# Graph attention with GpSimd's work given to VectorE and ScalarE, four mask buffers, and the last four tiles of a half bank by bank

**Profile.** The page is one execution under the profiler, slowest core; times in us unless marked ns, Lnnn a source line. Parts: engine busy times, 40 slices in busy tenths (PEclk is TensorE's granted clock), DMA queues, the critical chain, the costliest instruction groups (busy, mean ns, idle before and its releaser), DMA issues. The chain is left out here.

```text
span 2994.4 us, 35039 instructions
## 1 busy us (share of the span) xinstructions
PE 1958.0 (65%) x12099; PEld 1188.5 (40%) x12112; DVE 1803.4 (60%) x3891; ACT 1089.9 (36%) x1276; POOL 492.1 (16%) x298
## 2 busy tenths in 40 slices
PE   3948777778372688988489964363727250197948
PEld 2627677668131334444244443242414120043423
DVE  4538888888455778873021169999999626300142
ACT  1426555656253234543132142544534211310030
POOL 0045666663100021110000000000000004100000
PEclk9979888889696899998799987686959575598958
DMA  5600000000302300000321122010000022301001
GB/s 189 224 29 22 21 21 21 21 21 11 113 25 104 133 25 22 18 22 18 103 85 65 45 46 43 4 22 4 20 3 21 4 106 92 115 1 56 1 0 57
DMA packets 94856, 146.31 MB, mean 49 GB/s; under 512 B 28936, under 2 KB 58504, under 8 KB 91016
## 3 DMA queue, kind: packets, MB, share of 16 engines
q1 hardware_dynamic: 83056, 130.65, 13.1%
q0 software_dynamic: 7232, 12.59, 2.0%
q10 hardware_dynamic: 4448, 1.57, 0.2%
HBM read 89.61 MB, written 55.18 MB: 48 GB/s over the span
## 5 line engine op out<-in xcount | busy, mean ns | idle before, releaser
L566 PE MATMUL acc<-VB,A 128*128 x2048 | 419.7, 269 | 149.6 <-DVE off L549 113.8
L566 PE MATMUL acc<-VB,off 128*128 x2048 | 416.6, 270 | 0.0
L505 ACT ACTIVATE A<-A,d_step 128x1024 bf16<-128x1024 f32 x256 | 277.6, 1160 | 198.8 <-DVE A L547 198.0
L1234 PE MATMUL xo_ps_s<-xs,yT_hi_s 128*128 128x512 f16 x1024 | 315.0, 390 | 7.4 <-ACT xo_s L1309 5.2
L566 PEld LDWEIGHTS acc<-VB,A 128*128 128x128 bf16 x2048 | 219.9, 107 | 183.4 <-issue 158.9
L549 DVE TENSOR_TENSOR off<-AT,A 128x2048 bf16<-128x2048 bf16 x128 | 273.6, 2138 | 4.4
L547 DVE TENSOR_TENSOR A<-A,AT 128x2048 bf16<-128x2048 bf16 x128 | 206.2, 1611 | 106.8 <-PE acc L566 63.3
L1225 PE MATMUL ytr_s<-id_s,y_hi_s 128*128 128x128 f16 x512 | 45.2, 259 | 320.1 <-ACT y_hi_s L1293 320.1
L566 PEld LDWEIGHTS acc<-VB,off 128*128 128x128 bf16 x2048 | 216.8, 106 | 7.1
L1062 PE MATMUL o_ps_l<-g_hi,M 128*128 128x512 f16 x256 | 98.0, 383 | 166.8 <-ACTq L1071 166.8
L1234 PE MATMUL xo_ps_s<-xs,yT_lo_s 128*128 128x512 f16 x512 | 198.6, 388 | 0.0
(11 more groups left out here) (400 smaller groups left out, 3868.2 us busy)
## 6 DMA issues: line engine op xcount, KB each, us to landing
adj_rows<-in_adj SPq DMA_DIRECT2D x16, 1024.0 KB, 5.5
adj<-adj_rows SPq DMA_DIRECT2D x16, 512.0 KB, 2.9
A<-s_rows SPq DMA_DIRECT2D x8, 1024.0 KB, 7.2
sym_rows<-adj SPq DMA_DIRECT2D x16, 512.0 KB, 4.3
enc<-num SPq DMA_DIRECT2D x16, 260.0 KB, 4.8
enc_in<-enc SPq DMA_DIRECT2D x16, 260.0 KB, 2.7
A<-in_x SPq DMA_DIRECT2D x1, 4096.0 KB, 16.4
xs<-in_x SPq DMA_DIRECT2D x1, 4096.0 KB, 16.4
```

The source lines that it names most:

```text
L505: nc.scalar.activation(step[:, k % 2, e, :], s_bc[:, b, half * HALF:(half + 1) * HALF], ACT.Sigmoid, bias=keep["d_step"][:, bass.ds(h * NT ...
L566: last = nc.tensor.matmul(acc[j][:, g, :], side[:, k, e, bass.ts(j, P)], VB[:, h % 2, 4 * i + 2 * k + e, g].rearrange("p k c -> p (k c)"), ...
L1234: last = nc.tensor.matmul(o_ps[:], a[:, k, :], x[:, k, :], start=(k == 0 and s == 0), stop=(k == NT - 1 and s == 2))
```

**Starting point.**

| what | value |
|---|---|
| time, median of 3 runs | 2990.66 us (2981.99 to 2996.29) |
| profiled execution, its own time | 2996.14 us |
| its span | 2994.4 us |
| mean granted TensorE clock, whole span | 0.829 |
| attention stage, 180 to 760 us: VectorE busy | 476.4 us (256 operations) |
| ScalarE busy | 324.0 us |
| GpSimd busy | 351.7 us |
| granted TensorE clock in the stage | 0.86 |
| products of the stage (L566) | 4,096, starting from 201.5 to 747.0 us |
| idle before them, put on VectorE's L549 | 113.8 us |
| L549, one operation, least / median / most | 1.224 / 1.227 / 4.903 us |

**Reference program.**

```python
def _L0_gnn_ref(x, adj, W, a1, a2, ...):
    Wh = jnp.einsum('nf,hfd->hnd', x, W)
    e_src = jnp.einsum('hnd,hd->hn', Wh, a1)
    e_dst = jnp.einsum('hnd,hd->hn', Wh, a2)
    e = jax.nn.leaky_relu(e_src[:, :, None] + e_dst[:, None, :], ALPHA)
    e = jnp.where(adj[None] > 0, e, NEG)
    att = jax.nn.softmax(e, axis=-1)
    h = jnp.einsum('hnm,hmd->hnd', att, Wh)
    h = jax.nn.elu(h)
    ...
h = jnp.maximum(_layernorm(x, axis=-1), 0.0)
x = x + _L0_gnn_ref(h, adj, ...)
...
```

**Patch.** GpSimd has no work in the attention any more. VectorE scales Wh, forms the remainders of the split and sums the parts; ScalarE makes two of the three casts to bf16 and applies the row's factors while it takes the results out of PSUM, now in two instructions per bank instead of one. The sum of a half is one reduction over six numbers, cut into four pieces that stand between the mask operations of the next half. `on` and `off` have four buffers; `acc_sb` and `num` have one instead of two. TensorE's loop over groups of four tiles is written out, and the last group of a half goes bank by bank.

```diff
-    PAIRS = NT // 2
+    PAIRS, SLOTS = NT // 2, 4
...
+        on = keep["spare"][:, 2 * N // D:4 * N // D, :].rearrange("p t d -> p (t d)").bitcast(BF16).rearrange(
+            "p (a b n) -> p a b n", a=SLOTS, b=2)
+        off = m.sb("off", [P, SLOTS, 2, HALF], BF16)
+        step = m.sb("step", [P, 2, 2, HALF], BF16)
...
-        @block.gpsimd
-        def _(pool):
...
         @block.scalar
...
             def take_out(h, half):
                 u = 2 * h + half
-                act.wait_ge(num_ready, u + 1)
+                act.wait_ge(num_ready, 4 * u + 8)
                 for j in range(NB):
-                    act.wait_ge(acc_done, 4 * NB * u + 4 * NB + j + 1)
-                    nc.scalar.activation(acc_sb[:, half, j].rearrange("p g k c -> p (g k c)"),
-                                         acc[j][:].rearrange("p g c -> p (g c)"), ACT.Copy).then_inc(acc_ev, 1)
+                    act.wait_ge(acc_done, 4 * NB * u + 5 * NB + j + 1)
+                    for g, name in enumerate(("a_hi", "a_lo")):
+                        nc.scalar.activation(acc_sb[:, j, :, g, :].rearrange("p c k -> p k c"),
+                                             acc[j][:, g, :].rearrange("p (k c) -> p k c", k=3), ACT.Copy,
+                                             scale=keep[name][:, half * NB + j, bass.ds(h, 1)]).then_inc(acc_ev, 1)
+
+            def part(h, b, k):
+
+                if k:
+                    act.wait_ge(v_rest, h + 1)
+                else:
+                    act.wait_ge(v_scaled, 4 * h + 4)
+                if not (isinstance(h, int) and h < 2):
+                    act.wait_ge(acc_done, 2 * NB + 8 * NB * (h - 1))
+                nc.scalar.activation(VB[:, b, :, :, k, :], V[:], ACT.Copy).then_inc(v_ready, 1)
 
             def head(h, b, last=False):
                 for half in range(2):
                     for k in range(2, PAIRS):
                         steps(h, b, half, k)
+                        if not last and (half, k) in ((0, 5), (1, 5)):
+                            part(h + 1, 1 - b, half)
...
         @block.vector
...
+            def scaled(h, g):
+                if not (isinstance(h, int) and h == 0) and g == 0:
+                    dve.wait_ge(v_ready, 3 * h)
+                col = keep[("b_hi", "b_lo")[g]][:, :, bass.ds(h, 1)]
+                nc.vector.tensor_tensor(V[:, :, g, 0:E], keep["Wh"][:, :, bass.ds(h * E, E)],
+                                        col.to_broadcast([P, NT, E]), ALU.mult).then_inc(v_scaled, 1)
+                nc.vector.tensor_copy(V[:, :, g, E:C], col).then_inc(v_scaled, 1)
+
+            def rest(h, b, k):
+                dve.wait_ge(v_ready, 3 * h + k + 1)
+                if k == 0:
+                    nc.vector.tensor_tensor(V[:], V[:], VB[:, b, :, :, 0, :], ALU.subtract).then_inc(v_rest, 1)
+                else:
+                    nc.vector.tensor_tensor(VB[:, b, :, :, 2, :], V[:], VB[:, b, :, :, 1, :], ALU.subtract).then_inc(v_ready, 1)
+
+            def add_up(h, half, quarter):
+
+                tiles = slice(NB // 4 * quarter, NB // 4 * (quarter + 1))
+                if quarter == 0:
+                    dve.wait_ge(acc_ev, 2 * NB * (2 * h + half) + 4 * NB)
+                    dve.wait_ge(enc_out[1 - half], 16 * (h + half) + 16)
+                nc.vector.tensor_reduce(num[:, tiles], acc_sb[:, tiles].rearrange("p j c g k -> p j c (g k)"), AX.X,
+                                        ALU.add).then_inc(num_ready, 1)
+
+            def head(h, b, first=False, last=False):
                 for half in range(2):
                     for k in range(PAIRS):
...
-                        nc.vector.tensor_tensor(on[:, k % 2], step[:, k % 2], near, ALU.mult).then_inc(on_done, 1)
+                        nc.vector.tensor_tensor(on[:, k % SLOTS], step[:, k % 2], near, ALU.mult).then_inc(on_done, 1)
                         dve.wait_ge(on_done, q + 3)
-                        nc.vector.tensor_tensor(off[:, k % 2], near, on[:, k % 2], ALU.subtract).then_inc(off_ready, 1)
+                        nc.vector.tensor_tensor(off[:, k % SLOTS], near, on[:, k % SLOTS], ALU.subtract).then_inc(off_ready, 1)
+                        if not last:
+                            if half == 0 and k < 2:
+                                scaled(h + 1, k)
+                            if (half, k) == (0, 7):
+                                rest(h + 1, 1 - b, 0)
+                            if (half, k) == (1, 7):
+                                rest(h + 1, 1 - b, 1)
+                        if half == 1 and 3 <= k < 7:
+                            add_up(h, 0, k - 3)
+                        if half == 0 and 3 <= k < 7 and not first:
+                            add_up(h - 1, 1, k - 3)
...
+            def last_four(h, half):
+
+                i = PAIRS // 2 - 1
+                pe.wait_ge(off_ready, (2 * h + half) * PAIRS + 2 * i + 2)
+                for j in range(NB):
+                    for k in range(2):
+                        for e in range(2):
+                            for g in range(2):
+                                done = product(h, i, j, k, e, g, False, k == 1 and e == 1 and g == 1)
+                                if (j, k, e, g) == (NB - 1, 0, 1, 1):
+                                    done.then_inc(pair_used, 1)
+                    done.then_inc(acc_done, 1)
+
             with pe.Fori(0, H) as h:
                 pe.wait_ge(v_ready, 3 * h + 3)
                 for half in range(2):
-                    four_tiles(h, half, 0, True)
-                    with pe.Fori(1, PAIRS // 2) as i:
-                        four_tiles(h, half, i, False)
+                    for i in range(PAIRS // 2 - 1):
+                        four_tiles(h, half, i)
+                    last_four(h, half)
```

More of the change, by code:

```diff
@@ L398, in attention @@
         s_bc = keep["spare"][:, 0:2 * N // D, :].rearrange("p t d -> p (t d)").rearrange("p (b n) -> p b n", b=2)
-        step, on = (keep["spare"][:, k:k + N // D, :].rearrange("p t d -> p (t d)").bitcast(BF16).rearrange(
-            "p (a b n) -> p a b n", a=2, b=2) for k in (2 * N // D, 3 * N // D))
-        off = m.sb("off", [P, 2, 2, HALF], BF16)
+        on = keep["spare"][:, 2 * N // D:4 * N // D, :].rearrange("p t d -> p (t d)").bitcast(BF16).rearrange(
+            "p (a b n) -> p a b n", a=SLOTS, b=2)
+        off = m.sb("off", [P, SLOTS, 2, HALF], BF16)
+        step = m.sb("step", [P, 2, 2, HALF], BF16)
         V = m.sb("V", [P, NT, 2, C])
         VB = m.sb("VB", [P, 2, NT, 2, 3, C], BF16)
-        acc_sb = m.sb("acc_sb", [P, 2, NB, 2, 3, C])
-        num = m.sb("num", [P, 2, NB, C])
+        acc_sb = m.sb("acc_sb", [P, NB, C, 2, 3])
+        num = m.sb("num", [P, NB, C])
         acc = [m.ps(f"acc{j}", [P, 2, 3 * C]) for j in range(NB)]
-        names = "step_ready on_done off_ready pair_used v_own v_ready acc_done acc_ev sum_own num_ready".split()
-        (step_ready, on_done, off_ready, pair_used, v_own, v_ready, acc_done, acc_ev, sum_own,
+        names = "step_ready on_done off_ready pair_used v_scaled v_rest v_ready acc_done acc_ev num_ready".split()
+        (step_ready, on_done, off_ready, pair_used, v_scaled, v_rest, v_ready, acc_done, acc_ev,
          num_ready) = (sem(n) for n in names)
@@ L412, in attention @@
         enc_out = [sem("enc_out0"), sem("enc_out1")]
-        act_passed, pool_passed = sem("act_passed"), sem("pool_passed")
+        act_passed = sem("act_passed")
         block = m.block()
@@ L421, in send @@
                 for half in range(2):
-                    sp.wait_ge(num_ready, 2 * h + half + 3)
-                    sp.dma_start(enc_v[half, h], num[:, half]).then_inc(enc_out[half], 16)
+                    sp.wait_ge(num_ready, 4 * (2 * h + half) + 12)
+                    sp.dma_start(enc_v[half, h], num[:]).then_inc(enc_out[half], 16)
             for b in range(2):
@@ L494, in _ @@
         @block.scalar
         def _(act):
-            act.sem_inc(acc_ev, NB)
+            act.sem_inc(acc_ev, 2 * NB)
             def steps(h, b, half, k):
@@ L524, in head @@
                     take_out(h, half)
+            part(0, 0, 0)
             for k in range(2):
                 steps(0, 0, 0, k)
+            part(0, 0, 1)
             with act.Fori(0, H // 2 - 1) as i:
@@ L536, in _ @@
             dve.sem_inc(on_done, 2)
-            with dve.Fori(0, H) as h:
+            dve.sem_inc(num_ready, 8)
+            def scaled(h, g):
[19 more added lines that the diff above has]
+            def head(h, b, first=False, last=False):
                 for half in range(2):
@@ L546, in _, with product, four_tiles @@
                             dve.wait_ge(acc_done, NB * ((2 * h + half) * (PAIRS // 2) + k // 2 + 1))
-                        nc.vector.tensor_tensor(on[:, k % 2], step[:, k % 2], near, ALU.mult).then_inc(on_done, 1)
+                        nc.vector.tensor_tensor(on[:, k % SLOTS], step[:, k % 2], near, ALU.mult).then_inc(on_done, 1)
                         dve.wait_ge(on_done, q + 3)
```

(29 more changed lines are left out.)

**Effect.** New time over old: 0.967, so faster.

The kernel takes 2889.77 us (median of 4 runs, 2887.47 to 2891.55) where the kernel before took 2987.73 us (4 runs, 2981.99 to 2996.29): a ratio of 0.967, with a 95% interval of 0.964 to 0.970. It is 98 us faster; 2,905 was predicted, in a range of 2,875 to 2,945.

What follows compares the result with a forecast made beforehand. VectorE was taken to bound the attention stage at 54 us a head, 57 to 58 with waits; about 460 us for the products and some 5 us less at the start save about 85 us, giving 2,905 us (2,875 to 2,945).

Steps and rivals of the forecast that it cites:

- The main cause: Attention stage: VectorE's mask operations take 2.14 and 1.61 us instead of 1.22 because GpSimd disturbs them; 166 us excess goes.
- The price of the moved work: VectorE in attention: scaling, remainders and reductions add 14.5 us a head, 116 us in all; its total falls to 430 us.
- close to bounding the stage: VectorE bounds the attention stage at 54 us a head, against 44 for TensorE and 48 for ScalarE.
- the take-outs: ScalarE's 256 smaller take-outs in the attention take 0.25 us each, 64 us of its about 382 us.
- room for waits: With waits the attention takes 57 to 58 us a head where there were 68, about 460 us for the products.
- start and end: Attention's start: some 5 us less, since TensorE waits there for GpSimd's chain; nothing was counted for the end.
- The step that failed: Attention: four mask buffers and the last four tiles bank by bank let engines overlap; ScalarE tied 5.5 us per last group.
- The way to the other side: If GpSimd does not cause the slow mask operations: VectorE 596 us, attention 50 us longer, kernel 3,040 us; slower 0.04.

**Why the prediction was right, and where it missed.**

- **The main cause is that GpSimd no longer blocks VectorE.** The step said: the mask operations are longer than 1.22 us only because GpSimd works beside them, 166 us in all, and the change takes this away. Measured, their sum fell by 167.2 us, from 479.8 to 312.6 us. Moving the work, with neither other part, took the kernel from 2993.77 to 2928.11 us; four buffers per mask then made it 2890.75 us. Three more runs show cause and effect: with GpSimd's work left out of the old kernel and the instructions of the other engines as they were, the products' stretch fell from 545 to 394 us; with GpSimd's work kept and both other parts of the change added, the kernel took 2991.22 us, as before (2993.77 us); with useless GpSimd work added to the changed kernel, the stretch rose from 454 to 528 us. TensorE's granted clock rose with the change, from 0.88 to 0.94 in the stretch, but is not the cause: with the work moved alone it was 0.89 and the stretch 483 us, with GpSimd's work kept and both other parts in it was 0.92 and the stretch 535 us.
- **The price of the moved work.** It was put at 116 us for VectorE and a total of 430 us; the new groups make 120 us and the total is 433 us. That VectorE would be close to bounding the stage is right: it is busy for 401 of the 454 us of the stretch. But it is not alone: ScalarE is busy for 393 us and TensorE for 389 us, about 49 us a head where the prediction counted 44.
- **A term that was too small: the take-outs.** ScalarE's 256 halved take-outs were put at 0.25 us each, 64 us. They start 0.36 us apart in the changed kernel's timeline, which makes 92 us, and ScalarE is busy for 393 of the 454 us, almost as long as VectorE; VectorE waits 41 us for steps. I had scaled the old take-out's time by its elements, though the new ones, which have half the elements but also apply a factor and write with a stride, keep most of its length (0.36 for 0.40 us). It did not spoil the sum, since 57 to 58 us a head had room for waits, and 56.7 us were measured. That room, 3 to 4 us a head above VectorE's 54, was not worked out from any row, so that part of the agreement is luck.
- **A term that was too small: start and end.** About 5 us were given to the start, beside 85 us for the stretch; these terms make 90 us, though the prediction's total was only 85 us. The products begin 11.6 us earlier, and the last sums come out 5.4 us sooner behind the last product, since VectorE's four reductions take 3.6 us together, where GpSimd's chain took 8 us. The latter was not in the sum. These 12 us more, and 6.5 us more in the stretch (91.5 for 85), are what the two profiles show beyond the 90 us. Counted by the medians, the kernel gained 98 us where 85 us were predicted.
- **The step that failed: that four buffers and the last group bank by bank together should let the engines overlap.** The four buffers do: with the work moved and neither part the kernel took 2928.11 us, with four buffers and the old order 2890.75 us, with all of the change 2889.77 us. The order does nothing beside four buffers, and with two buffers it made the kernel slower, 2952.10 against 2928.11 us: it holds both mask buffers to the last bank, and VectorE's wait for them rose from 72.7 to 97.5 us.
- **The way to the other side**, that the slow masks were not GpSimd's doing and the stage would grow by 50 us, is ruled out by the same three runs: the masks average 1.24 and 1.28 us with GpSimd's work left out, 1.93 and 1.89 us with it kept, and 1.50 and 1.52 us beside its useless work.

**What to carry to other kernels.**

Look at the least, median and greatest duration of VectorE's two-input operations, and beside the long ones at what GpSimd runs: if the long ones end just behind GpSimd's, work that GpSimd seems to take off VectorE may cost VectorE more than doing it. Here GpSimd's 352 us of work lengthened VectorE's by 167 us, and VectorE needed only 120 us to take over its share, with ScalarE making two of the three casts and applying the factors. Test the parts of a change alone and together: four buffers with the new order were worth nothing while GpSimd blocked VectorE, four buffers alone were worth 37 us once it did not, and a reordering that removes a visible wait of TensorE brought nothing, since TensorE then waited for masks instead.

**What the runs showed of the hardware that had not been expected.**

- Not every VectorE operation is disturbed. Beside a GpSimd that multiplies its tile almost without pause (471 of 500 us), operations with two SBUF inputs rose by a sixth to a quarter (2.32 to 2.69 us, 1.22 to 1.5 us), while the reduction with one input stayed at 0.95 us. The same section of the Trainium skill ("SBUF — State Buffer", "Who interferes with whom") says that a reduction never contends on this chip; this run agrees. One input is not enough to be spared, though: VectorE's copies of 16 elements, with one input, rose from 0.18 to 0.59 us in half of the cases and to 0.49 us in the others:

```profile
L518 DVE COPY V<-b_hi 128x16 f32 x4 | 2.4, 594 | 0.0
```

- GpSimd suffers too: its 260-element multiplication takes 0.62 us at the least, and 1.48 us in the median of that run.
- How much VectorE loses may depend on the length of GpSimd's instructions. The old kernel's, of up to 4.8 us, busy for 326 of 545 us, stretched a mask operation to as much as 4.9 us, with means of 1.61 and 2.14 us; short ones, busy for 497 of 528 us, lengthened it only to 1.5 us in the mean. The two kernels differ in more than that, and no run varied the length alone.
- GpSimd's first operation with tensors as inputs starts late. In the kernel before its configuration instruction stands at 172.0 us and its first operation at 183.4 us, while VectorE begins its first operation of the attention in the changed kernel at 172.7 us. The Trainium skill ("GPSIMD Engine Reference", section "Instruction dispatch") gives about 6 us for the load of freshly loaded code at a first call; the gap here is 11.4 us. In the run with GpSimd's work left out it first fills a tile, at 172.7 us, and 11.0 us pass between that and its first multiplication; no run separates what the gap consists of.
- A take-out of 195 elements and one of 390 differ little: 0.36 against 0.40 us from start to start. The smaller ones also apply a factor and write with a stride, and no run separates the three.
- What was left open: behind the attention, the kernels whose last group went tile by tile with the work moved took 9 to 12 us longer to the end (2245.4 and 2248.3 us from the last `enc<-num`, against 2236.7 us), with the same code in those stages. TensorE is busy there for 1423.8 and 1426.9 us with 7,379 instructions, against 1417.5 us for as many in the changed kernel, which points to the granted clock; one profile each does not show it, and no run was made on it.
